# A new front end and attention for an mLSTM block with a routed expert layer, and biases folded into its weights

## The diff under test

The layer norm is taken in four groups of eight tiles, with a start value of the inverse root from ScalarE. One weight of 144 columns gives the centred values (written straight into the output tile, with a column of ones) and the logits; the queries of all tokens are projected before attention too. The gate chain's cumulative sum is a matmul with a triangle of ones; its results are split into three bf16 parts, written to memory and read back as the rows of two factors, whose product is the log decay; a second matmul adds the mask. Attention takes the three blocks of the whole lower triangle, without a state: scores, one exponential of 512 columns for each block, a product, and a values sum whose four heads are the column tiles of one bank; a further matmul turns its result back into token rows. The routing runs ahead of attention, and x, whose buffer the queries take, is loaded again at its end. The first bias of the experts is folded into the weights: since a normalised row sums to zero, the last row of w1 is subtracted from the others and replaced by the bias.

```diff
+            sp.wait_ge(s_gs, 3)
+            sp.dma_start(g_dram.rearrange("n h b s -> (h b) n s"), gs).then_inc(s_gw, 16)
+            sp.wait_ge(s_ns, 3)
+            sp.dma_start(n_dram.rearrange("n h b s -> (h b) n s"), ns).then_inc(s_nw, 16)
+            sp.wait_ge(s_left, 2)
+            for i in range(4):
+                if i == 0:
+                    sp.wait_ge(s_gw, 16)
+                sp.dma_start(left[32 * i:32 * i + 3 * NH, :, :],
+                             g_dram[:, :, NBS * i:NBS * (i + 1), :].rearrange("n h b s -> (n h) b s")).then_inc(s_lr[i], 16)
+                if i == 0:
+                    sp.wait_ge(s_nw, 16)
+                sp.dma_start(right[32 * i + 3 * NH:32 * i + 3 * NH + 3, :, :, :],
+                             n_dram[:, :, NBS * i:NBS * (i + 1), :]).then_inc(s_lr[i], 16)
+
             for e in range(E):
+                sp.dma_start(w1_sb[:, e, :], w1[e]).then_inc(s_w1, 16)
 ...
+            sp.wait_ge(s_w1, 16 * E)
+            sp.dma_start(w1_sb[P - 1:P, :, :], b1.unsqueeze(0)).then_inc(s_b1, 16)
+            for e in range(E):
+                if e >= 3:
+                    sp.wait_ge(s_sub, e - 2)
+                sp.dma_start(last_row[:, e % 3, :], w1[e, D - 1:D, :].partition_broadcast(P)).then_inc(s_bc[e % 3], 16)
+
+            sp.wait_ge(s_sc, B)
+            for g in range(NPC):
+                ts = slice(g * TP, (g + 1) * TP)
+                sp.dma_start(x_sb[:, ts, :], x_t[:, ts, :]).then_inc(s_xr, 16)
...
+            pool.wait_ge(s_maskc, 1)
+            pool.affine_select(out=maskn[:, :, :], in_=maskn[:, :, :], compare_op=ALU.is_ge, fill=NEG,
+                               base=0, pattern=[[0, NH], [1, P]], channel_multiplier=-1).then_inc(s_maskc, 1)
+            pool.tensor_copy(ident_bf[:, :], ident[:, :]).then_inc(s_maskc, 1)
...
+            pool.wait_ge(s_gs, 1)
+            pool.tensor_tensor(grest, gg, gs[:, 0, :], ALU.subtract).then_inc(s_grest, 1)
+            pool.tensor_tensor(gs[:, 1, :], gg, gs[:, 0, :], ALU.subtract).then_inc(s_gs, 1)
+            pool.wait_ge(s_grest, 1)
+            pool.wait_ge(s_gs, 2)
+            pool.tensor_tensor(gs[:, 2, :], grest, gs[:, 1, :], ALU.subtract).then_inc(s_gs, 1)
+
+            pool.wait_ge(s_fill, 16)
+            pool.wait_ge(s_pos, 1)
+            for t in range(T):
+                pool.indirect_dma_start(xs_dram, bass.IndirectOffsetOnAxis(ap=pos[:, t:t + 1], axis=0),
+                                        xw[:, t, :], None).then_inc(s_scat, 16)
...
-                        last = act.activation(dm[:, b % 2, k, h, :], src, ACT.Exp,
-                                              bias=tm[:, k, NH * b + h:NH * b + h + 1])
+                act.activation(dm[:, b % 2, :, m, :], bank[(3 * b + m) % 2][:, :].rearrange("p (h t) -> p h t", h=NH),
+                               ACT.Exp).then_inc(s_dm, 1)
+
+            def evac_u(b):
+                act.wait_ge(s_ut, b + 1)
+                if b >= 1:
+                    act.wait_ge(s_o, b)
+                act.activation(uTs[:, :], bank[6][:, 0:S], ACT.Copy).then_inc(s_ute, 1)
...
-                    for c in range(HC):
-                        last = act.activation(sg[:, j % 2, c, :], bank[2 * (j % 2) + 1][:, c * P:(c + 1) * P], ACT.Sigmoid,
-                                              bias=wc[:, j % 3, H2 + HC + c:H2 + HC + c + 1])
-                    last.then_inc(s_th, 1)
+                    act.activation(sg[:, j % 2, :, :].rearrange("p c t -> p (c t)"), bank[2 * (j % 2) + 1][:, :],
+                                   ACT.Sigmoid).then_inc(s_th, 1)
...
+            def evac_vl(c):
+                n = min(3, T - 3 * c)
+                dve.wait_ge(s_vl, c + 1)
+                src = bank[2 + c % 4][:, 0:n * VL].rearrange("p (t c) -> p t c", c=VL)
+                dve.tensor_copy(lgt[:, 3 * c:3 * c + n, :], src[:, :, D:VL])
+                dve.tensor_copy(u_all[:, 3 * c:3 * c + n, :, 0:DH - 1],
+                                src[:, :, 0:D].rearrange("p t (h d) -> p t h d", h=NH)[:, :, :, 0:DH - 1]).then_inc(s_vld, 1)
+
+            variance(0)
+            variance(1)
+            newton(0)
+            normalised(0)
...
+            dve.wait_ge(s_f, 1)
+            dve.wait_ge(s_e, 2)
+            dve.tensor_scalar(f_one, f_exp, 1.0, None, ALU.add).then_inc(s_e1, 1)
+            dve.wait_ge(s_e1, 1)
+            link(dve.scalar_tensor_tensor(f_exp, f_one, -1.0, f_exp, ALU.add, ALU.subtract))
+            link(dve.scalar_tensor_tensor(f_exp, f_tok, 0.0, f_exp, ALU.min, ALU.add))
+            dve.wait_ge(s_lnr, 1)
+            dve.tensor_tensor(f_one, f_abs, f_exp, ALU.subtract).then_inc(s_nlf, 1)
+            for ins in router:
+                link(ins)
             dve.tensor_tensor(oh[:, :, :].rearrange("p e t -> p t e"), rmax[:, :].unsqueeze(2).to_broadcast([P, T, E]),
                               desc8[:, :].unsqueeze(1).to_broadcast([P, T, E]), ALU.is_equal).then_inc(s_oh, 1)
+            dve.wait_ge(s_ggc, 1)
+            dve.tensor_tensor_scan(mm, gg, gg, -BIG, ALU.max, ALU.max).then_inc(s_mm, 1)
+            dve.wait_ge(s_mm, 1)
+            dve.tensor_scalar(ns[:, 0, :], mm, -1.0, None, ALU.mult).then_inc(s_ns, 1)
+            dve.wait_ge(s_ns, 1)
+            link(dve.scalar_tensor_tensor(nrest, mm, -1.0, ns[:, 0, :], ALU.mult, ALU.subtract))
+            dve.tensor_copy(ns[:, 1, :], nrest).then_inc(s_ns, 1)
+            dve.wait_ge(s_ns, 2)
+            dve.tensor_tensor(ns[:, 2, :], nrest, ns[:, 1, :], ALU.subtract).then_inc(s_ns, 1)
+            dve.wait_ge(s_cs, 1)
+            dve.tensor_tensor(fdiff, bank[3][0:R, 0:S], mm, ALU.subtract).then_inc(s_fd, 1)
+            dve.wait_ge(s_cnt, 1)
+            dve.tensor_copy(cnt[:, :, :], bank[4][:, 0:E * T].rearrange("p (e t) -> p e t", e=E))
+            link(dve.tensor_copy(pos3[:, :, :], bank[4][:, E * T:2 * E * T].rearrange("p (e t) -> p e t", e=E)))
...
+            for part in range(4):
+                routing(part)
+            dve.wait_ge(s_flp, 1)
+            dve.tensor_copy(tm[:, :, :], bank[5][:, 0:2 * R].rearrange("p (k r) -> p k r", k=2)).then_inc(s_tm, 1)
...
+            def weigh(b):
+                dve.wait_ge(s_sc, b + 1)
                 if b >= 2:
+                    dve.wait_ge(s_ut, b - 1)
+                for m0, m1 in ((0, 2), (2, 3)):
+                    dve.wait_ge(s_dm, 3 * b + m1)
+                    dve.tensor_tensor(cm[:, b % 2, :, m0:m1, :], dm[:, b % 2, :, m0:m1, :],
+                                      head_bank[:, :, m0 * P:m1 * P].rearrange("p h (m t) -> p h m t", t=P), ALU.mult).then_inc(s_cm, 1)
 
             def outputs(b):
                 dve.wait_ge(s_o, b + 1)
+                dve.tensor_copy(u_all[:, 2 * b:2 * b + 2, :, :].rearrange("p k h d -> p (k h d)"),
+                                bank[7][:, 0:2 * NH * DA]).then_inc(s_oe, 1)
 
             def attention():
                 for b in range(B):
+                    weigh(b)
+                    if b >= 1:
+                        outputs(b - 1)
+                    if 5 <= b < 5 + E:
+                        fold_row(b - 5)
+                outputs(B - 1)
+                dve.wait_ge(s_sub, E)
+                dve.wait_ge(s_b1, 16)
+                copy_w(0)
+
+            def fold_row(e):
+                if e == 0:
+                    dve.wait_ge(s_w1, 16 * E)
+                dve.wait_ge(s_bc[e % 3], 16 * (e // 3 + 1))
+                w = w1_sb[0:P - 1, e, :]
+                dve.tensor_tensor(w, w, last_row[0:P - 1, e % 3, :], ALU.subtract).then_inc(s_sub, 1)
...
                     dve.wait_ge(s_yp, j - 1)
-                for c in range(HC):
-                    last = dve.scalar_tensor_tensor(uT[:, j % 2, c, :], bank[2 * (j % 2)][:, c * P:(c + 1) * P],
-                                                    wc[:, j % 3, H2 + c:H2 + c + 1], sg[:, j % 2, c, :], ALU.add, ALU.mult)
-                last.then_inc(s_uu, 1)
+                flat = "p c t -> p (c t)"
+                dve.tensor_tensor(uT[:, j % 2, :, :].rearrange(flat), bank[2 * (j % 2)][:, :], sg[:, j % 2, :, :].rearrange(flat),
+                                  ALU.mult).then_inc(s_uu, 1)
...
+            def values(q):
+                pe.wait_ge(s_xTe, q + 1)
                 for t in range(4 * q, 4 * q + 4):
+                    c = t // 3
+                    if t % 3 == 0 and c >= 4:
+                        vl_free(c - 4)
+                    last = pe.matmul(bank[2 + c % 4][:, t % 3 * VL:(t % 3 + 1) * VL], xnT[:, t * P:(t + 1) * P], wvl[:, :],
                                      start=True, stop=True)
+                    if t % 3 == 2 or t == T - 1:
+                        last.then_inc(s_vl, 1)
...
+            def log_decay(b, m):
+                n = 3 * b + m
+                i, j = b // NBS, b % NBS
+                rows = slice(32 * i, 32 * i + 3 * NH + 3)
+                s0 = P if m == 2 else 0
+                t0 = P if m >= 1 else 0
+                if n >= 2:
```

(209 more changed lines are left out.)

598 lines of the change are left out of this document (229 added, 369 removed).

## The program it belongs to

```python
xn = layernorm(x)                                # x: (16, 256, 128)
q, k, v = headwise(xn, wq), headwise(xn, wk), headwise(xn, wv)   # 4x4 blocks
ig, fg = [xn,xn,xn] @ wi.T + bi, [xn,xn,xn] @ wf.T + bf          # per head
cs = cumsum(log_sigmoid(fg))
log_D = where(tril, cs[s] - cs[t], -inf) + ig[t]
m = max_t(log_D);  D = exp(log_D - m)
C = (q @ k.T / sqrt(32)) * D
h = (C / (max(abs(sum_t C), exp(-m)) + 1e-8)) @ v
s = layernorm_per_head(h) * (1 + ln_w)
e = argmax(xn @ router_w + router_b)             # one of 8 experts for each token
a, g = split(xn @ w1[e] + b1[e])                 # 512 and 512
y = (a * sigmoid(g)) @ w2[e] + b2[e]
out = x + s * silu(y)
```

## Where the time went without the edit

| | |
|---|---|
| time, median of three | 273.7 us |
| the profiled execution's own time | 273.89 us |
| span of the profiled execution | 272.1 us |
| mean granted TensorE clock | 0.91 |
| busy share: TensorE matmul, VectorE, ScalarE, GpSimd | 85%, 71%, 53%, 43% |
| chain that ended last: TensorE, VectorE, issue, DMA | 56%, 22%, 8%, 5% |
| front end, to the first scores of attention | 0 to 49.3 us |
| granted clock, 17 to 34 and 34 to 49.3 us | 0.75, 0.50 |
| granted clock, 49.3 to 80 and 80 to 131 us | 0.78, 0.93 |

### Profiler output for the unedited kernel

How to read it: one execution, slowest core, us unless ns; L and a number is a source line. 1 busy time by engine, 2 the same in 40 slices (tenths; PEclk the granted TensorE clock), 3 DMA queues, 4 the chain that set the end, 5 groups by cost and what they waited for, 6 DMA issues and landing times.

```text
span 272.1 us, 6308 instructions
## 1 busy us (share of the span) xinstructions
PE 231.5 (85%) x1828; PEld 210.1 (77%) x1828; DVE 192.4 (71%) x653; ACT 144.5 (53%) x447; POOL 116.7 (43%) x146
## 2 busy tenths in 40 slices
PE   0389968789799898899999999899999999998850
PEld 0269945678798797798899999899989898995510
DVE  3886284378585565657488798989889989876291
ACT  0134062545256555655667876687767676862030
POOL 6241000221678888882004234634553345346150
PEclk9998555688689979979999999999999999999996
DMA  7799998332324545544000110111101110000595
GB/s 195 183 366 359 298 197 122 154 130 90 124 91 144 177 134 127 185 124 122 2 0 23 59 44 27 41 59 48 44 20 53 51 48 22 25 25 15 147 315 156
DMA packets 31009, 30.94 MB, mean 114 GB/s; under 512 B 3294, under 2 KB 25830, under 8 KB 30976
## 3 DMA queue, kind: packets, MB, share of 16 engines
q1 hardware_dynamic: 27456, 26.19, 34.7%
q0 software_dynamic: 2272, 4.22, 4.3%
q10 hardware_dynamic: 1248, 0.13, 0.4%
HBM read 21.58 MB, written 9.41 MB: 114 GB/s over the span
## 4 chain that ended last, share of the span: by engine, by line
PE 56%; DVE 22%; issue 8%; DMA 5%; ACT 3%; DVEq 2%; SPq 2%; POOL 0%; ACTq 0%; POOLq 0%
PE bank L1000 12%; PE bank L1041 8%; PE bank L1032 7%; PE head_bank L1032 7%; PE head_bank L960 5%; DVE dm L837 4%; PE head_bank L899 4%; DMA x_sb<-in_L_attn_x 2%; PE bank L1006 2%; PE bank L937 2%; PE bank L988 2%; DVE cm L724 2%; PE bank L941 2%; DMA xw<-y_tokens 2%; ACT dm L519 1%
## 5 line engine op out<-in xcount | busy, mean ns | idle before, releaser
L394 POOL DMA_INDIRECT y_tokens<-ffn,xs_sb x39 | 41.3, 1060 | 74.2 <-DVE ffn L854 73.5
L1041 PE MATMUL bank<-w_sb,dm 128*128 x312 | 42.4, 279 | 3.4 <-DVE dm L837 2.9
L1041 PEld LDWEIGHTS bank<-w_sb,dm 128*128 128x128 f32 x312 | 37.9, 192 | 5.5 <-issue 5.5
L1032 PE MATMUL bank<-ffn,wc 128*128 128x128 f32 x320 | 39.6, 276 | 1.2 <-DVE wc L700 1.2
L1032 PEld LDWEIGHTS bank<-ffn,wc 128*128 128x128 f32 x320 | 37.5, 192 | 1.6 <-DVE wc L700 1.6
L378 POOL TENSOR_SCALAR_AFFINE_SELECT dm<-dm 128x512 f32<-128x512 f32 x32 | 19.9, 642 | 43.6 <-ACT dm L467 43.4
L1000 PE MATMUL bank<-va,cm 128*128 128x33 f32 x256 | 32.6, 284 | 6.2 <-DVE cm L724 6.1
L1000 PEld LDWEIGHTS bank<-va,cm 128*128 128x128 f32 x256 | 32.0, 203 | 7.6 <-issue 6.6
L1032 PE MATMUL head_bank<-ffn,wc 128*128 128x128 f32 x304 | 37.3, 275 | 0.3 <-DVE wc L700 0.3
L467 ACT ACTIVATE dm<-mb,tm 128x128 f32<-128x128 f32 x120 | 36.5, 390 | 0.0
L389 POOL DMA_INDIRECT xs_sorted<-xw,pos x32 | 31.2, 975 | 11.4 <-issue 8.1
(11 more groups left out here) (183 smaller groups left out, 379.8 us busy)
## 6 DMA issues: line engine op xcount, KB each, us to landing
mb<-minus_max SPq DMA_DIRECT2D x15, 512.0 KB
w_sb<-in_L_ffn_w SPq DMA_DIRECT2D x8, 512.0 KB, 7.5
xs_sorted<-pad_row SPq DMA_DIRECT2D x1, 2515.5 KB, 18.0
xs_sb<-xs_sorted SPq DMA_DIRECT2D x13, 193.5 KB, 2.6
x_sb<-in_L_attn_x SPq DMA_DIRECT2D x8, 256.0 KB, 5.1
xw<-y_tokens SPq DMA_DIRECT2D x8, 256.0 KB, 4.3
out_x<-xw SPq DMA_DIRECT2D x8, 256.0 KB, 3.4
y_tokens<-ffn,xs_sb POOLq DMA_INDIRECT x39, 2.3
```

Of the source, the lines that this page charges most:

```text
L394: pool.indirect_dma_start(y_dram, bass.IndirectOffsetOnAxis(ap=xs_sb[:, j // CH % NX, j % CH, D:DW].bitcast(I32), axis=0), ys_sb[:, j // C ...
L1032: last = pe.matmul(bank[2 * (j % 2) + k][:, c * P:(c + 1) * P], wc[:, j % 3, m:m + P], xsT[:, j % 2, :], start=True, stop=True)
L1041: last = pe.matmul(bank[6 + j % 2][:, 0:D], uT[:, j % 2, c, :], w2_sb[:, bass.ds(e * (HC * D) + c * D, D)], start=(c == 0), stop=(c == HC ...
```

## Forecast, written ahead of the run

Attention was taken as bound by scores then weighing in turn, with TensorE's work beside them, the experts by TensorE. Front 50, attention 59, re-read 3, experts 111 and end 21 made 244; with unseen waits 246 us, range 232 to 266.

## Timing with the edit

The kernel now needs 6.7% more time.

The changed kernel takes 292.6 us (median of ten runs, 291.6 to 294.5); the kernel before took 277.9 us (median of ten runs, 273.1 to 284.8). The ratio is 1.067, with a 95% interval of 1.062 to 1.072: slower by 6 to 7%, where 246 us and a clear gain had been forecast. Some executions of either kernel fall in a slower state, and every ratio here is taken from the others alone, so it is not the quotient of the two medians.

A forecast was written before the change was run, and what follows sets the result against it.

The forecast's parts named there:

- the attention term: Attention stage: 16 sequences at 3.7 us make 59 us, 24 less than before.
- the select that leaves GpSimd: Attention: the select was listed among the work that leaves, with state, its projections and the separate values; no size of its own.
- The size of an attention turn: One sequence in attention: scores 1.0, weighing about 1.9, with hand-overs 3.2; taken as 3.7 us because of TensorE's own work.
- The strongest opposite case: Attention: column tiles in turn, 2.7 us instead of 1.0, and a low clock give 88 us, some 281 in all; slower 0.07.
- The clock: Named only in the opposite case, as low in a front stretched by 9 us; no term in the sum.
- The re-read of x: Between attention and experts: x loaded again queues ahead of the first expert rows, some 3 us.
- Front, experts and end: Stages around attention: start to first scores near 50 us, 39 expert blocks at 2.85 making 111, the end some 21 us.
- VectorE's surplus: Expert blocks: VectorE's surplus during the norm goes, bias-and-gate products taking about 0.68 us instead of 1.36; TensorE sets the pace.

## Looking back

### Why the prediction was wrong

The prediction was 246 us, 10% faster, with a sum of front 50, attention 59, re-read 3, experts 111 and end 21 us. Measured were 292.6 us, 6.7% slower than the kernel before.

**The step that failed is the attention term, "16 x 3.7 = 59 us", because the sum gave no term to the scatter of the sorted tokens.** First to last scores, 15 turns, took 96.1 us where 55.5 had been forecast. The change takes the masks of attention from GpSimd, and with them the breaks that had stood between its scatters: before, from the fourth sequence on, three scatters of 0.97 us and then the two selects (1.23 us in all); after, 32 scatters in one row, 1.26 us apart. While that row runs, the signals that TensorE gives to other engines arrive late: the first values sum's 15.9 us late in the changed kernel, and 32 us late with the weights loaded early. Towards its end TensorE's own matmuls come one in 2.1 to 2.8 us. From 56.6 to 99.3 us attention did two turns. With the weights loaded early, and nothing but the scatter under way, the stall stayed (296.3 us). With the scatter held back to 76 us, attention ran at full pace beside loads of 382 GB/s, and got through only two turns between 80.3 and 123.8 us, while the scatter ran to 117.7 (295.8 us). With only two scatters issued for each sequence the kernel took 263.4 us, 0.943 of the kernel before, and with a fill of 1 us behind each scatter 266.0 us. The unbroken row of scatters is thus the cause of the measured outcome: pacing alone turns a ratio of 1.067 into 0.943.

The prediction counts the select that leaves GpSimd as a gain and does not mention what that engine still does. No wait in the program ties attention to the scatter, but a row of scatters without a break holds attention up all the same. The change in its rhythm could be read from the diff, and the trace of the kernel before has the effect in small (start us, us, engine, line, operation):

```profile
92.53 0.73 PE L960 MATMUL head_bank<-qT,xnT 32*128 32x128 f32 x16
...
93.60 1.23 POOL L378 TENSOR_SCALAR_AFFINE_SELECT dm<-dm 128x512 f32<-128x512 f32 x2
...
94.39 1.28 DVE L724 TENSOR_TENSOR cm<-dm,head_bank 128x512 f32<-128x512 f32 x2 [0.93 <-PE head_bank L960]
```

The scores end on TensorE at 93.26 us, and VectorE, idle for 0.93 us, gets their signal at 94.37, when the three scatters are over and the selects run. In each of the eight turns between 83 and 119 us this signal is 0.4 to 1.1 us late and comes 0.8 to 0.9 us behind the end of the third scatter; where the scores end with no scatter beside them (66.2 and 123.4 us) it takes 0.05. A row of three thus cost a turn of 4.9 us up to 1.1 us, and the change made it a row of 32.

**The size of an attention turn** was forecast at 3.7 us. Undisturbed it is 3.48 us, and the four heads' column tiles do run side by side: the values sum of a sequence takes 0.79 us, where 1.0 was reckoned side by side and 2.7 one after the other. The strongest opposite case that the prediction named, 281 us from column tiles in turn and a low clock, is thus not what made the kernel slow.

**The clock** was not in the sum. After the stall, in which TensorE had hardly worked, its granted clock was 0.50 until 114 us (the 1.2 GHz level), and a turn took 6.36 us (99.31 to 105.67) instead of 3.48. With the paced scatter too the first turns, between 51 and 70 us at a clock of 0.61, took 5 to 6.4 us. These three turns are 6.2 of the 10.2 us by which the 15 turns there, 62.4 us, exceed 52.2 (15 x 3.48).

**The re-read of x**, which is loaded again ahead of the first expert rows, was put at 3 us. Moved behind them it gave 3.8 us in the kernel with the paced scatter. In the changed kernel itself the stretch from the last scores to the first expert matrices is 12.6 us against 4.9 before, so there it may cost up to 7.7 us, an estimate from this difference: the issues of the re-read and a landing of 5.1 us for the rows behind it make up most of that chain. No run moved it alone.

**Front, experts and end** came out near their terms: 51.6 for 50, 114.2 for 111, 21.7 for 21 us. The experts gained 4.8 us instead of 7; one product and one sigmoid of 512 columns (682 and 580 ns) took VectorE's surplus away, and the blocks run at TensorE's 2.79 us for most of the stage.

With the scatter paced and the re-read moved the kernel stands at 0.927 of the one before, where the forecast had 0.90. So most of the forecast gain was in the change, and the order in which two kinds of transfer are issued, the scatter above all, gave it back.

Whether the fetch of instructions had a part in the stall was a rival. The Trainium skill, "Runtime: NRT & Kernel Launch", section "Instruction fetch mechanics", says that a sequencer fetches its next page of 16 KiB itself, while it runs. The trace agrees: between 30 and 113 us one page of 16 KiB came, at 81.0 us, in the queue whose 16 pages fit TensorE's number of instructions (so its owner is inferred); it took 1.1 us, and none came at the end of a wait. With the weights loaded early none came between 32.6 and 99.4 us, through the whole stall.

What remains open is the path on which the row of scatters holds TensorE's signals. The profile models where a matmul ends, so no run tells whether the signal alone is late or the matmul itself. The Trainium skill, "VectorE: DVE Perf Modes", section "The TRN2 errata — SBUF-src ops pay a fixed extra latency per instruction", warns of a bug by which event-accel increments of semaphores at a high rate from one engine can deadlock another, and advises to space dense increments that several engines make on completion. No run here deadlocked, and none shows whether the increments of the scatters, their descriptors or their writes are at work; that spacing the scatters cures the stall, two kernels show (263.4 and 266.0 us). How short a break would do, and whether the break or the lower rate does it, was not tried.

### What to carry to other kernels

When a change takes work from an engine that also issues indirect transfers, look at what paced them: a row of GpSimd scatters without a break all but stopped TensorE here, though nothing in the program joins the two. Pace such a row, by a signal of the stage beside it or by other work in between, and look in the trace, that of the kernel before too, for signals that arrive long after the instruction that gave them has ended. And put a re-read that is wanted at the end behind the loads that are wanted next.

### What the runs showed of the hardware

- While GpSimd issued indirect scatters of 128 rows every 1.26 us without other work, signals of TensorE came up to 32 us late at ScalarE and VectorE (values sum in the changed kernel 59.7 to 75.58 us; with the weights loaded early 64.2 to 96.26), while a signal of ScalarE went through in under 0.1 us (75.99 to 76.04). In rows of three scatters, in the kernel before, TensorE's signal of the scores was 0.4 to 1.1 us late. With a fill of 0.96 us behind each, one scatter every 2.2 us, turns of attention were mostly 3.48 us.
- With the scatter held back, loads of 382 GB/s (60 to 70 us) beside attention cost it nothing that the trace shows: turns of 3.48 us between 62 and 76 us.
- The write of the gates' bf16 parts to memory took 7.3 us from issue to landing instead of 2.3 when the weights were loaded early, with their last loads issued just ahead of it; the first scores of attention came 2.3 us later (53.8 instead of 51.6 us).
